# Weight tiles dealt evenly over the attention loop, averaged values transposed in another bank, FFN loads on GpSimd's queue, prologue reordered

### Which function is being tuned?

```python
mod = (silu(c) @ wmod).reshape(4, 6, 1, 1024)
sa, ca, ga, sb, cb, gb = (mod[:, j] for j in range(6))
ga, gb = (sign * maximum(abs, 0.25) of each)
h = layernorm(x) * (1 + ca) + sa                    # x: 4 x 4096 x 1024
k, q, v = h @ Wk.T, h @ Wq.T, h @ Wv.T
alpha = softmax(q @ (k @ Wa.T).T)                   # 4096 x 4096 per entry
x = x + ga * (alpha @ (v @ Wb.T))
h = layernorm(x) * (1 + cb) + sb
# lin(x, W, b, A, B) = x @ fake_quant(W).T + b + 2 * (x @ A.T) @ B.T
x = x + gb * lin(gelu(lin(h, W_fc, ...)), W_proj, ...)
```

### Which lines change?

The ring of weight tiles is dealt anew. The eight tiles of the attention gate (`wmod` 16 to 23), which stood between the first scores and the loop, go into step 0's slots. The 32 tiles of W_fc for the maximum, 16 in each of steps 0 and 1, are spread over steps 0 to 3; those of W_proj over steps 3 to 8. The rounded tiles, four in each of steps 2 to 15 and eight in step 16, are five in each of steps 4 to 15 and four in step 16. The first maximum's round trip is asked for at step 3, the second's at step 8 (before at steps 1 and 9). The averaged values are transposed in `pOb`, which shares the bank of `pO`, and no longer in `pT`. GpSimd's queue, not SyncE's, gets the first h2 and W_fc loads. In the prologue, x tiles 0 to 7 are loaded and normalized before the 16 `wmod` tiles, all by VectorE; three buffers of statistics stand where there were two, a norm comes two tiles after its statistics, and the queries are spread over tiles 8 to 27. The LoRA operands are padded with zeros from 16 to 128 partitions.

```diff
 def quants_at(i):
-    if i < 2 or i > 16:
-        return range(0)
-    if i == 16:
-        return range(56, 64)
-    return range(4 * (i - 2), 4 * (i - 2) + 4)
+    if 4 <= i <= 16:
+        return range(5 * (i - 4), min(5 * (i - 4) + 5, 64))
+    return range(0)
+def halves_in(i, s):
+    first = (0, 1, 2, 4, 5, 7, 8, 10, 10)
+    qs = quants_at(i)
+    return range(2 * qs[0] + first[s], 2 * qs[0] + min(first[s + 1], 2 * len(qs))) if qs else range(0)
+def gates_at(i):
+    return range(16, 24) if i == 0 else range(0)
-def amax_at(i):
-    if i < 2:
-        return range(16 * i, 16 * i + 16)
-    if i < 8:
-        return range(32 + 5 * (i - 2), 32 + 5 * (i - 2) + 5)
-    return range(62, 64) if i == 8 else range(0)
+def amax_in_slots(i):
+    return {1: range(3, 11), 2: range(14, 22), 3: range(25, 32)}.get(i, range(0))
+def amax_after(i):
+    if i < 3:
+        return range(11 * i, 11 * i + 3)
+    if i == 3:
+        return range(32, 34)
+    return range(34 + 6 * (i - 4), 34 + 6 * (i - 4) + 6) if i <= 8 else range(0)
...
+def queries_at(t):
+    if not 8 <= t < 28:
+        return range(0)
+    g, j = (t - 8) // 5, (t - 8) % 5
+    return range(8 * g + (0, 2, 4, 5, 7)[j], 8 * g + (2, 4, 5, 7, 8)[j])
...
-    amc = sb(es, "amc", [128, 64])
+    amc = sb(es, "amc", [128, 32])
+    amr = sb(es, "amr", [128, 128])
...
-    loraA = sb(eA, "loraA", [16, 1024], BF16)
-    loraB = sb(eA, "loraB", [16, 1024], BF16)
+    loraA = sb(eA, "loraA", [128, 1024], BF16)
+    loraB = sb(eA, "loraB", [128, 1024], BF16)
...
     def sync_program(e):
...
-        for i in range(17):
-            if i == 15:
-                e.wait_ge(sem["qk"], 64)
-                e.wait_ge(sem["hs"], 64)
-                sync_h2(e, 0)
-                for v in range(2):
-                    e.wait_ge(sem["qst%d" % v], 16 * 16)
-                sync_wfc(e, 0)
-                sync_wfc(e, 1)
-            for u in range(ring_base(i), ring_base(i + 1)):
-                sync_unit(e, u)
-            if i == 15:
-                sync_wfc(e, 2)
+        for u in range(NUNITS):
+            sync_unit(e, u)
...
     def gpsimd_program(e):
...
-            if i == 1:
+            if i == 3:
                 gpsimd_amax(e, 0)
-            if i == 9:
-                e.wait_ge(sem["qst0"], 16 * 16)
+            if i == 8:
                 gpsimd_amax(e, 1)
...
             if i == 14:
...
+                e.wait_ge(sem["qk"], 64)
+                e.dma_start(out=bfc_col[:], in_=bfc_in).then_inc(sem["ldf"], 16)
+                load_h2(e, 0)
+                for v in range(2):
+                    e.wait_ge(sem["qst%d" % v], 16 * 16)
+                for fq in range(3):
+                    load_wfc(e, fq)
...
     def vector_program(e):
...
+        for t in range(8):
+            vector_stats(e, t)
+            if t >= 2:
+                vector_norm(e, t - 2)
...
-        for t in range(NT + 1):
+        vector_hT(e, 0)
+        for t in range(8, NT + 2):
             if t < NT:
                 vector_stats(e, t)
-            if t >= 1:
-                vector_norm(e, t - 1)
-            if t >= 6 and (t - 6) % 4 == 0 and (t - 6) // 4 < 4:
-                vector_hT(e, (t - 6) // 4)
+            if t >= 10:
+                vector_norm(e, t - 2)
+            if t in (10, 15, 20):
+                vector_hT(e, t // 5 - 1)
...
     def scalar_avT(e, i):
-        e.wait_ge(sem["tr"], tr_av(i) + 1)
+        e.wait_ge(sem["at"], i + 1)
...
-            k = e.activation(out=avT[:, f * 128:(f + 1) * 128], in_=pT[:, f * 128:(f + 1) * 128],
+            k = e.activation(out=avT[:, f * 128:(f + 1) * 128], in_=pOb[:, f * 128:(f + 1) * 128],
...
     def tensor_avT(e, i):
         e.wait_ge(sem["av"], i + 1)
-        e.wait_ge(sem["te"], tr_av(i))
+        if i:
+            e.wait_ge(sem["oe"], 2 * i)
+        else:
+            e.wait_ge(sem["xe"], NT)
```

More of the change, by code:

```diff
@@ L24, with loras_to @@
     "bs", "sdx", "xn0", "xn1", "xt", "xe", "ht", "qm", "qe", "qs0", "qs1", "ql0", "ql1",
[4 rows of a table removed]
[4 rows of a table added]
     "pj", "o6", "x6", "x6d0", "x6d1", "outd0", "outd1")
 def quants_at(i):
-    if i < 2 or i > 16:
-        return range(0)
-    if i == 16:
-        return range(56, 64)
-    return range(4 * (i - 2), 4 * (i - 2) + 4)
-def loras_at(i):
-    if i in (2, 10):
-        return 2
-    return 1 if i in (4, 6, 8, 12, 14, 16) else 0
-def amax_at(i):
-    if i < 2:
-        return range(16 * i, 16 * i + 16)
-    if i < 8:
-        return range(32 + 5 * (i - 2), 32 + 5 * (i - 2) + 5)
-    return range(62, 64) if i == 8 else range(0)
+    if 4 <= i <= 16:
[5 more added lines that the diff above has]
+    return range(2 * qs[0] + first[s], 2 * qs[0] + min(first[s + 1], 2 * len(qs))) if qs else range(0)
+def loras_to(k):
+    return 2 + k // 8 + (k >= 32)
+def loras_at(i):
+    qs = quants_at(i)
+    if not qs:
+        return 0
+    return loras_to(qs[-1]) - (loras_to(qs[0] - 1) if qs[0] else 0)
+def gates_at(i):
[8 more added lines that the diff above has]
+    return range(34 + 6 * (i - 4), 34 + 6 * (i - 4) + 6) if i <= 8 else range(0)
 def mods_at(i):
@@ L65, in mods_at, with simple_at, simple_base, ring_quant @@
     return range(0)
-def ring_base(i):
[L70 to L76, removed]
+def simple_at(i):
+    return (loras_at(i) + len(gates_at(i)) + len(amax_in_slots(i)) + len(amax_after(i))
+            + len(mods_at(i)))
+def simple_base(i):
+    return sum(simple_at(j) for j in range(i))
+def ring_base(i):
+    return simple_base(i) + sum(len(quants_at(j)) for j in range(i))
+def ring_quant(i, k):
+    k0 = quants_at(i)[0]
+    return ring_base(i) + k - k0 + loras_to(k) - (loras_to(k0 - 1) if k0 else 0)
+def ring_after(i):
+    return ring_base(i + 1) - len(amax_after(i)) - len(mods_at(i))
 def transposes_before(i):
[L81 to L84, removed]
+    return sum((2 <= j <= 17) + 4 * (j <= 15) for j in range(i))
 def tr_h2(i):
@@ L92, in tr_alpha, with item_of, norm_steps @@
 def tr_alpha(i, c):
[L94 to L101, removed]
+    return transposes_before(i) + (2 <= i <= 17) + c
+def item_of(t):
+    return 40 + t if t < 8 else 56 + t
+def queries_at(t):
[3 more added lines that the diff above has]
+    return range(8 * g + (0, 2, 4, 5, 7)[j], 8 * g + (2, 4, 5, 7, 8)[j])
+def norm_steps(t):
+    return t + sum(1 for u in range(t) if u >= 8 and u % 2)
 def stats_before(t):
-    m = max(t - 1, 0)
-    return 2 * t + m + m // 2
+    return 2 * t + norm_steps(max(t - 2, 8 if t >= 8 else 0))
 def norms_before(t):
-    return 2 * min(t + 2, NT) + t + t // 2
+    return 2 * min(t + 3, NT if t >= 8 else 8) + norm_steps(t)
 def build():
@@ L172, in build @@
     lv = [sb(es, "lv%d" % i, [128, 6]) for i in range(2)]
-    st = [sb(es, "st%d" % i, [128, 16]) for i in range(2)]
-    st2 = sb(es, "st2", [128, 16])
+    st = [sb(es, "stx%d" % i, [128, 16]) for i in range(3)]
+    st2 = st[0]
     warm = sb(es, "warm", [128, 1])
@@ L219, in build @@
     outb = [sb(eF, "outb%d" % i, [128, 1024]) for i in range(2)]
+    bfc_col = sb(eF, "bfc_col", [128, 32])
     eF.close()
@@ L254, in wait_prologue_item, with unit_position @@
     def wait_prologue_item(e, n):
-        if n < 56:
+        if n < 40:
             e.wait_ge(sem["pd"], n + 1)
+        elif n < 48:
+            wait_normed(e, n - 40)
+        elif n < 64:
+            e.wait_ge(sem["pd"], n - 7)
         else:
             wait_normed(e, n - 56)
-    def unit_source(u):
-        if u < 8:
-            return wmod_in[16 + u]
+    def unit_position(u):
         i = 0
@@ L266, in unit_source, with unit_quant, lora_source @@
             i += 1
-        v = u - ring_base(i)
[L268 to L288, removed]
+        return i
+    def unit_quant(u):
+        i = unit_position(u)
+        for k in quants_at(i):
+            if ring_quant(i, k) == u:
+                return k
+        return None
+    def lora_source(k, v):
+        if k < 32:
+            return afc_in if k == 0 and v == 0 else bfcT_in[k // 8]
+        return bpjT_in if k == 32 and v == 0 else apj_in[(k - 32) // 8]
+    def unit_source(u):
+        i = unit_position(u)
+        k = unit_quant(u)
+        if k is not None:
+            return wfc_in[k] if k < 32 else wpj_in[k - 32]
+        v = u - ring_base(i)
+        if v < len(gates_at(i)):
+            return wmod_in[gates_at(i)[v]]
+        for k in quants_at(i):
+            if k % 8 == 0 and 0 < ring_quant(i, k) - u <= (2 if k in (0, 32) else 1):
+                return lora_source(k, u - ring_quant(i, k) + (2 if k in (0, 32) else 1))
+        v = u - ring_after(i)
+        if v >= 0:
+            if v < len(amax_after(i)):
+                k = amax_after(i)[v]
+                return wfc_in[k] if k < 32 else wpj_in[k - 32]
+            return wmod_in[mods_at(i)[v - len(amax_after(i))]]
+        return wfc_in[amax_in_slots(i)[u - ring_base(i)]]
     def wait_unit_done(e, u):
@@ L315, in sync_program @@
                 src = wq_in[(n - 32) * 128:(n - 31) * 128, :]
```

(201 more changed lines are left out.)

43 lines of the change are left out of this document (16 added, 27 removed), and 8 rows, old and new, of the table SEMAPHORES.

### What does the profiler show before the change?

How to read it: one execution, slowest core, us unless ns; L and a number is a source line. 1 busy time by engine, 2 the same in 40 slices (tenths; PEclk the granted TensorE clock), 3 DMA queues, 4 the chain that set the end, 5 groups by cost and what they waited for, 6 DMA issues and landing times.

```text
span 1423.0 us, 17694 instructions; the slowest of 8 cores (1412.2 to 1423.0 us)
## 1 busy us (share of the span) xinstructions
PE 1216.1 (85%) x6024; PEld 557.6 (39%) x6144; DVE 591.8 (42%) x1000; ACT 475.0 (33%) x721; POOL 123.4 (9%) x131
## 2 busy tenths in 40 slices
PE   4994967485799999999599899299899999999998
PEld 1442533132344444444244344144344444444443
DVE  3467654564556566665265654225021021012002
ACT  0435773132434433444134443043401401401410
POOL 0000000001110011111011110111021001001000
PEclk9996988698899999999799999599999999999999
DMA  9994763885555655554865463745951022022001
GB/s 281 325 316 143 199 197 93 231 217 117 157 178 187 207 187 178 173 193 98 138 182 173 157 205 107 232 149 184 285 188 59 1 65 83 1 60 89 0 30 59
DMA packets 85287, 218.03 MB, mean 153 GB/s; under 512 B 25104, under 2 KB 25104, under 8 KB 85200
## 3 DMA queue, kind: packets, MB, share of 16 engines
q1 hardware_dynamic: 76288, 185.81, 44.0%
q0 software_dynamic: 8912, 31.08, 7.0%
HBM read 174.90 MB, written 41.96 MB: 152 GB/s over the span
## 4 chain that ended last, share of the span: by engine, by line
PE 69%; DMA 13%; DVE 7%; ACT 5%; issue 4%; SPq 1%; DVEq 0%; POOL 0%; ACTq 0%; POOLq 0%
PE pS L1096 15%; PE pS L1005 11%; PE pV L1079 9%; PE pV L1119 8%; PE pTf L1119 4%; PE pO L1064 4%; PE pO L1119 4%; PE pS L988 3%; DMA wst<-wfc_in 3%; ACT avT L886 3%; DMA wst<-wmod_in 2%; PE pV L1024 2%; DMA ringw<-wbT_in 2%; PE pT L1044 2%; DMA wst<-wpj_in 2%
## 5 line engine op out<-in xcount | busy, mean ns | idle before, releaser
L1005 PE MATMUL pS<-xnT,qt 128*128 128x512 bf16 x980 | 244.9, 391 | 29.9 <-ACT alpha L864 27.4
L1079 PE MATMUL pV<-xn_tm,alphaT 128*128 128x512 bf16 x1007 | 225.5, 382 | 44.4 <-DVE qbf L709 27.8
L1096 PE MATMUL pS<-xnT 128*128 128x512 bf16 x750 | 170.4, 383 | 0.9
L1079 PEld LDWEIGHTS pV<-xn_tm,alphaT 128*128 128x128 bf16 x1024 | 99.9, 98 | 164.6 <-issue 49.2
L1005 PEld LDWEIGHTS pS<-xnT,qt 128*128 128x128 bf16 x1024 | 99.5, 100 | 138.5 <-issue 40.4
L709 DVE SCALAR_TENSOR_TENSOR qbf<-wst,pV 128x512 bf16<-128x512 f32 x128 | 86.7, 683 | 108.7 <-PE pV L1024 76.4
L567 DVE TENSOR_TENSOR outb<-pV,gbs_row 128x512 f32<-128x512 f32 x16 | 10.3, 686 | 284.9 <-PE pV L1119 284.9
L905 ACT ACTIVATE hidA<-pS,bfc_col,scol 128x512 bf16<-128x512 f32 x64 | 49.2, 781 | 218.8 <-PE pS L1096 218.8
L803 ACT ACTIVATE alphaT<-pT 128x1024 bf16<-128x1024 bf16 x64 | 65.5, 1024 | 167.4 <-PE pT L1044 167.4
L1096 PEld LDWEIGHTS pS<-xnT 128*128 128x128 bf16 x768 | 75.1, 99 | 91.4 <-issue 5.0
L639 DVE TENSOR_REDUCE negm<-pS 128x1 f32<-128x1024 f32 x64 | 78.2, 1222 | 70.4 <-PE pS L1005 70.2
(11 more groups left out here) (157 smaller groups left out, 1413.0 us busy)
## 6 DMA issues: line engine op xcount, KB each, us to landing
wst<-wfc_in SPq DMA_DIRECT2D x64, 512.0 KB, 5.1
wst<-wpj_in SPq DMA_DIRECT2D x64, 512.0 KB, 4.9
wst<-wmod_in SPq DMA_DIRECT2D x32, 512.0 KB, 4.9
ringw<-x_in SPq DMA_DIRECT2D x22, 512.0 KB, 5.3
x_t<-x_in POOLq DMA_DIRECT2D x16, 512.0 KB, 5.2
x_sc<-x_t POOLq DMA_DIRECT2D x16, 512.0 KB, 4.3
wfcq_sc<-qbf SPq DMA_DIRECT2D x32, 256.0 KB, 2.3
wpjq_sc<-qbf SPq DMA_DIRECT2D x32, 256.0 KB, 2.8
```

The costliest lines, as they stand in the source:

```text
L1005: k = e.matmul(out=pS[n % 2][:, s % 2 * 512:(s % 2 + 1) * 512], lhsT=qt[i % 2][:, f * 128:(f + 1) * 128], rhs=xnT[:, g * 4096 + f * 512:g ...
L1079: k = e.matmul(out=pV[:, vc * 512:(vc + 1) * 512], lhsT=alphaT[:, j * 128:(j + 1) * 128], rhs=xn_tm[:, j * 1024 + vc * 512:j * 1024 + (vc ...
L1096: i = e.matmul(out=fbank[n % 4], lhsT=wfc[oc // 8][:, ic * 1024 + oc % 8 * 128: ic * 1024 + (oc % 8 + 1) * 128], rhs=h2[tb % 2][:, ic * 51 ...
```

### What were the times without the change?

| | |
|---|---|
| time, median of 3 runs | 1423.71 us (1423.44 to 1424.77) |
| profiled execution: time, span of its slowest core | 1424.55 us, 1423.0 us |
| spans of the 8 cores | 1412.2 to 1423.0 us |
| TensorE matmuls | 1216.1 us, 85% |
| VectorE / ScalarE / GpSimd | 591.8 / 475.0 / 123.4 us |
| chain that ended last | PE 69%, DMA 13%, DVE 7%, ACT 5%, issue 4% |
| DMA | 218.03 MB, mean 153 GB/s |

### What happened to the run time?

The edit saved 5.7% of the run time.

The changed kernel takes 1345.79 us where the kernel before took 1424.77 in the same rounds: ratio 0.9427, 95% interval 0.9409 to 0.9445, so about 82 us less. The ratio, and the 82 us with it, is of undisturbed executions (1341.79 to 1345.79 us for the changed kernel); two others of its five had cores at a lower clock.

What follows compares the result with a forecast made beforehand. The prediction took TensorE to bound the kernel, mostly kept waiting where the change acts. It summed 1423.7 - 75 (loop's tiles and loads) - 13 (prologue) - 8 (bank) to about 1328 us, range 1306 to 1362.

Steps and rivals of the forecast that it cites:

- Most of the 100 us lost around steps 0 to 2, 9 to 10 and 14 to 15 comes back, net 75: Attention loop: spreading gate and maximum tiles and taking FFN loads out of the tile queue recovers most lost time, net 75.
- The wait for the first maximum at step 4: Attention loop, step 4: still waits about 10 us for the first maximum, limiting the recovery to net 75.
- the FFN's start: Start of the FFN: still waits about 7 us, limiting the recovery to net 75.
- the term of 8 us for more tiles a step: Attention loop: eleven or twelve tiles a step where there were nine cost some 8 us.
- The prologue brings 13 us: Before the loop: normalizing eight tiles during the folds and lagging norms by two bring it forward 15 to 20, counted 13.
- The second half of the term: Prologue: query storage and reload become exposed, so 13 us are counted of the 15 to 20.
- The bank removes the 21.7 us that transposes wait for the averaged values' eviction, worth 8: Attention loop: moving averaged values to the projection's bank removes 21.7 us of weight transposes' waits; 8 counted.
- two more LoRA products a step: Attention loop: two more LoRA products a step eat part of the 21.7 us the bank removes.
- The slower way, nine steps of 54 us because tiles arrive late: Steps 0 to 8: tiles late with three buffers, some 54 us each, 14 over, time near 1445; chance of slower 0.04.

### Why was the prediction right, and where its terms were off?

The forecast was 1328 us, 96 less; measured were 1345.79 and 82 less, inside the range of 1306 to 1362. **The main cause of the gain is the new deal of weight tiles over the loop's steps, the largest of the parts, though not all of it.** With deal and prologue alone the kernel took 1378.44 us, 0.9653 of before, 49 of the 82 us, and by the trace none of the 49 is the prologue's. Then, one part added at a time: with the LoRA operands padded as well 0.9585, with the FFN loads on GpSimd's queue as well 0.9467, with the averaged values in the projection's bank as well 0.9427. In us of 1424.8 that is 49, 10, 17 and 6. The order matters: with the old deal put back into the full change the kernel took 1371.73 us, so the deal put in last is worth 26 us, and the queue put in last 10; alone on the kernel before, bank and padding gave 15 and 16. The prologue was not run by itself.

- **Most of the 100 us lost around steps 0 to 2, 9 to 10 and 14 to 15 comes back, net 75: right in kind, too large.** Deal and queue gave 49 + 17 = 66. Up to step 3's end the trace is 61 us shorter, since the gate's 8 tiles and W_fc's 32 no longer stand in two steps, and steps 2 and 3 have no rounded tiles any more. But steps 4 to 9 grew from 241.7 to 267.1 us. The wait for the first maximum at step 4 was sized right (10 expected, 12.0 in the trace), and so, nearly, the FFN's start (7 expected, 10.2). Mis-sized was the term of 8 us for more tiles a step: steps 5 to 8 took 39.3 to 43.7 us, where with the old deal they took 37.2 to 39.1, which is 17 in all; some 3 of them are the fifth rounded tile's own (an undisturbed step with five takes 37.9). Missed was the second maximum, whose loss was counted as gained. Its round trip moved from the end of step 9 to that step's beginning, and the loss moved with it: steps 9 and 10 together take 93.8 us with the old deal and 93.8 with the new, some 18 over two undisturbed ones. TensorE's waits say how: in step 10 before, then in steps 9 and 10 after (who waited for whom, us in total, times, longest):

```profile
PE pV L1024 <- DVE loraA L722: 17.1, 1, 17.1
```

```profile
PE pV L1088 <- DVE qbf L756: 9.6, 2, 9.1
...
PE pV L1088 <- DVE loraA L779: 2.8, 1, 2.8
```

  Step 10 hardly waits any more for LoRA operands behind the maximum, and step 9 waits instead for rounded tiles, whose stores are late while the round trip is under way.

- **The prologue brings 13 us: wrong.** The first scores ended at 238.6 us and before at 235.3. The step that failed was to expect that x tiles normalized during the folds let the queries start earlier. The queries' input needs x tiles 0 to 3 and all 16 modulation tiles, in one queue: these were items 40 to 59 before and are items 40 to 63 now, with the modulation tiles last. VectorE's last product of a modulation tile and its first queries' input, before, then after:

```profile
101.50 1.23 DVE L578 SCALAR_TENSOR_TENSOR ringw<-ringw,scb 128x1024 f32<-128x1024 f32 x1 [0.85 <-DMA ringw<-wmod_in]
...
123.80 2.67 DVE L631 TENSOR_SCALAR xnT<-xnT,ca,modc 128x512 bf16<-128x512 bf16 x8
```

```profile
121.21 1.23 DVE L628 SCALAR_TENSOR_TENSOR ringw<-ringw,scb 128x1024 f32<-128x1024 f32 x1
...
125.38 2.67 DVE L685 TENSOR_SCALAR xnT<-xnT,ca,modc 128x512 bf16<-128x512 bf16 x8 [2.66 <-ACT xnT L907]
```

  What the x tiles gained, the modulation tiles lost, and the folds ended later too, at 119.9 us and not at 106.2. An experiment moved ScalarE's early square roots out of the folds' evictions: the folds ended 9 us earlier, at 110.9, and the queries' input started at 126.6 us all the same, right behind the modulation tiles. The second half of the term was right: the query store and reload became exposed, 8.07 and 3.10 us on the chain, and the next tile's reload made TensorE wait another 8.5 us in step 1.

- **The bank removes the 21.7 us that transposes wait for the averaged values' eviction, worth 8: right in size, not in the reason.** With the transposes put back alone the kernel took 1350.75 us, 6 more, while 14.1 us of waits returned. Alone on the kernel before the same bank gave 15. The forecast let two more LoRA products a step eat part of the 21.7; but there are 128 of them in both kernels, only dealt over fewer steps. The trace points to the ring as what eats it: a TensorE step shortened by bank and padding (37.2 us with four rounded tiles, from 39.8) has little use for it where eleven to thirteen tiles a step in three buffers set the pace.

- **The padded LoRA operands were not priced at all: an omitted term of 10 to 16 us.** Alone, padding from 16 to 128 partitions took 1.2 us off every ordinary step, 39.8 to 38.6, and the kernel took 1410.21 us. By luck it made up for most of the prologue's missing 13, so the total came nearer than the terms.

- **The slower way, nine steps of 54 us because tiles arrive late: did not happen.** Steps 1 to 8 took 33.8 to 50.2 us, 41.2 on average; steps 1 to 3, with eleven, eleven and nine tiles and no rounded ones, took 43.6, 33.8 and 33.8 us. The tiles' lateness is there, at some 14 us over steps 5 to 8.

What stays open: how much of the 18 us in steps 9 and 10 is the round trip itself and how much other traffic. A kernel without the second round trip was not tried, so that the round trip makes the stores late, here and below, is argued from the trace alone.

### What carries over to other kernels?

Deal work that shares an in-order ring over all steps that have slack; but look then at the busier steps too: where a fuller ring sets the pace, a shorter TensorE path gains little. Asking earlier for a result that goes through memory takes the wait for it away, but not what its traffic costs others: compare both steps together before counting it as gained. Before moving loads to start a stage earlier, list everything the stage's first instruction needs in the queue's order: a reorder within the set changes nothing. Price every line of a diff in the trace, also the ones that look like housekeeping.

### What did the runs show of the hardware?

A product on 16 rows among products on 128 rows costs its neighbours time. By itself it is no longer (385 ns against 379 with padding, medians of 128), but in the two traces compared it started 1.82 us after the scores before it and not 1.72, and the next instruction started 0.32 us behind it and not 0.22; padded with zeros, 128 products gave 16 us. In the kernel before, over one step, the weight loads of these products (group, busy us, mean ns, idle us before) have the most idle time before each of them, 3.4 us for 8 loads; with padding it is 2.0 us:

```profile
L1024 PEld LDWEIGHTS pV<-loraB,loraA 16*128 16x128 bf16 x8 | 0.7, 91 | 3.4 <-issue 3.4
```

The Trainium skill, "TensorEngine Tiling (Array Packing)", section "Key Properties", says: "Mode switching requires drain". The 0.2 us would fit that; that the 16-row product is run in such a mode no run here shows.

In all four of the maxima's round trips, two before and two after, the core's DMA engines stand idle for 3 us or more while a store of 512 bytes is in flight. The maximum's column goes out as 128 runs of 4 bytes and took 16.6 and 16.1 us to land before the change, 9.7 and 15.4 after it, where a 256 KB store of a rounded tile takes 3.2 (median, after). The DMA view of the changed kernel, 596 to 640 us in 40 slices (busy tenths, then GB/s):

```profile
DMA  9797799506900002631199999008999998769955
GB/s 406 287 78 283 250 276 350 213 0 227 82 0 0 0 0 11 19 15 15 41 160 166 361 341 52 0 11 287 322 393 348 311 331 283 270 188 179 186 238 238
```

The column's store is issued at 601.0 and lands at 616.4. From 608 to 612 us the engines move nothing, though a store of a rounded tile, issued at 605.5, has not landed either and needs 13.37 us; from 612 to 617 they are at most 0.6 busy and move 11 to 19 GB/s. The next such store falls into the load that brings the maximum back, and needs 11.29 us. The kernel before shows the same in its second round trip, whose store is issued at 668.7 us: a tile load issued at 669.4 landed 18.7 us later. The Trainium skill, "DMA: Bandwidth & Descriptors", section "Specifications", gives 512 bytes as the least transfer for line rate, with read-modify-write below. The trace agrees in kind, since 512 bytes in runs of 4 took longer to land than 256 KB; why the engines stand idle meanwhile, and whether the small packets hold the others up, was not tried.
